# Group variance in a fused RWKV and experts kernel: one full-precision product, or two one-pass products of split squares

## The edit

The squares are written three times by ScalarE instead of two: `sq` in fp32, `sq_hi` rounded to fp32r, and the copy `yc`. A subtraction on VectorE, `square_low`, makes `sq_lo` = `sq` - `sq_hi` in fp32r. The variance is the sum of two products with the block matrix, now held in fp32r. In the chunks it stands behind the product from the state; its `square_low` stands behind the masks of the next chunk. That of the last chunk stands at the head of VectorE's next body, and its product later within the next item's value projection. `sq_hi` has one buffer, so its writer waits for the variance before. A few small tiles are moved or share storage to make room.

```diff
             def variance(b, c):
-                pe.wait_ge(s_sq, b.at(8, 2 * c + 2))
-                pe.matmul(LOW[c % 2][:], blk, sq[:, c % 2, :], start=True, stop=True).then_inc(s_var, 1)
+                pe.wait_ge(s_sq, b.at(12, 3 * c + 3))
+                pe.wait_ge(s_sqlo, b.at(4, c + 1))
+                pe.matmul(LOW[c % 2][:], blk[:], sq_hi[:], start=True, stop=False)
+                pe.matmul(LOW[c % 2][:], blk[:], sq_lo[:, c % 2, :], start=False, stop=True).then_inc(s_var, 1)
...
-                        if (b - 1).exists() and (tt, m) == (1, 3):
+                        if (b - 1).exists() and (tt, m) == (2, 1):
                             variance(b - 1, KT - 1)
...
                     if c > 0:
-                        variance(b, c - 1)
                         state_ready(b, c)
                     state_product(b, c)
                     if c > 0:
                         from_state(b, c)
+                        variance(b, c - 1)
...
                 act.activation(sq[:, c % 2, :], LOW[c % 2][:], ACT.Square).then_inc(s_sq, 1)
+                wait(act, s_var, b.at(4, c))
+                act.activation(sq_hi[:], LOW[c % 2][:], ACT.Square).then_inc(s_sq, 1)
                 act.activation(yc[:, c % 2, :], LOW[c % 2][:], ACT.Copy).then_inc(s_sq, 1)
...
+            def square_low(b, c):
+                dve.wait_ge(s_sq, b.at(12, 3 * c + 2))
+                dve.tensor_tensor(sq_lo[:, c % 2, :], sq[:, c % 2, :], sq_hi[:].bitcast(F32), ALU.subtract).then_inc(s_sqlo, 1)
...
                 now, before, last = b.exists(), (b - 1).exists(), (b - 2).exists()
                 lap = last and now
+                if before:
+                    square_low(b - 1, KT - 1)
                 if now:
                     mixed_tile(b, 4)
...
                         mask(b, c, i)
                         if i == 0 and c < KT - 1:
                             k_decay(b, c)
+                    if c > 0:
+                        square_low(b, c - 1)
                     if c < KT - 1:
                         state_step(b, c)
```

More of the change, by code:

```diff
@@ L43 @@
 EXP_LN, GELU = "natural_log_exp_and_others", "gelu_and_others"
-C_ID, C_TRI, C_BLK = (128 * i for i in range(3))
-C_TAIL = 3 * 128
+C_ID, C_TRI = (128 * i for i in range(2))
+C_TAIL = 2 * 128
 C_PRI = C_TAIL + 1
@@ L52 @@
 CW = C_TRASH + 2 * KT
-C_LAG, C_GT, C_Q = (128 * i for i in range(3))
+C_LAG, C_GT, C_Q, C_BLK = (128 * i for i in range(4))
 def shape_constants():
@@ L60, in shape_constants @@
     one = np.ones((P, 1))
-    parts = [p == q, p < q, p // N == q // N,
+    parts = [p == q, p < q,
              P - 1 - p, one * (E - np.arange(E)), one * (CAP * np.arange(E)), B * T + KT * p + r,
              B * T + KT * p + r + 1, B * T + CAP + KT * p + r + 1,
-             np.maximum(q - p - 1, 0), q > p, q + 0 * p]
+             np.maximum(q - p - 1, 0), q > p, q + 0 * p, p // N == q // N]
     out = np.concatenate([np.asarray(x, np.float32) for x in parts], axis=1)
-    assert out.shape == (P, CW + 3 * 128)
+    assert out.shape == (P, CW + 4 * 128)
     return out
@@ L120, in build @@
         eps = sb("eps", [P, 1])
+        blk = sb("blk", [P, P], F32R)
         maa_sb = sb("maa_sb", [P, 4, KT])
@@ L132, in build @@
         subj_sb = sb("subj_sb", [1, B], I32)
-        lg = sb("lg", [P, 8, KT, E])
-        rs = sb("rs", [P, 12, KT])
+        lg = sb("lg", [P, 7, KT, E])
+        rs = sb("rs", [P, 8, KT])
         cnt = sb("cnt", [P, E])
@@ L139, in build @@
         b1_sb = sb("b1_sb", [P, E, KT])
-        tok_f = sb("tok_f", [P, 2, KT])
-        tok_i = sb("tok_i", [P, 2, KT], I32)
-        gate_e = sb("gate_e", [P, 2, KT])
         p_hi = sb_a("p_hi", [P, 4, KT, D], F32R)
@@ L172, in build @@
         yc = sb_a("yc", [P, 2, D])
+        with ExitStack() as overlaid:
+            sq_lo = overlaid.enter_context(nc.sbuf_tensor("sq_lo", [P, 2, D], F32R))
         sq = sb_a("sq", [P, 2, D])
+        sq_hi = sb_a("sq_hi", [P, D], F32R)
         x1h = sb_a("x1h", [P, KT + 2, D])
@@ L188, in build @@
         lq_alt = hs_flat[:, 2 * D:4 * D].rearrange("p (n t) -> p n t", n=2)
-        table_cst = yc[:, 0, 0:3 * P]
+        table_cst = yc[:, 0, 0:4 * P]
         vmean = sq[:, 0, 0:KT * H].rearrange("p (k h) -> p k h", k=KT)
@@ L207, in build @@
         b2_sb = sb_e("b2_sb", [P, 2, D])
+        tok_f = sb_e("tok_f", [P, 2, KT])
+        tok_i = sb_e("tok_i", [P, 2, KT], I32)
+        gate_e = sb_e("gate_e", [P, 2, KT])
         experts_memory.close()
@@ L214, in build @@
         tri = cst[:, C_TRI:C_TRI + P]
-        blk = cst[:, C_BLK:C_BLK + P]
         s_cst = sem("s_cst")
@@ L253, in build @@
         s_sq = sem("s_sq")
+        s_sqlo = sem("s_sqlo")
+        s_blk = sem("s_blk")
         s_ln = sem("s_ln")
@@ L404, in _ @@
             sp.dma_start(cst[:], consts[:, 0:CW]).then_inc(s_cst, 16)
-            sp.dma_start(table_cst, consts[:, CW:CW + 3 * P]).then_inc(s_cst, 16)
+            sp.dma_start(table_cst, consts[:, CW:CW + 4 * P]).then_inc(s_cst, 16)
             sp.dma_start(rate_h[:, 1, :], decay_heads.to_broadcast([P, H])).then_inc(s_cst, 16)
@@ L779, in _ @@
             pe.wait_ge(s_init, 2)
+            pe.wait_ge(s_blk, 1)
             attention_bodies(body)
@@ L859, in _ @@
             act.activation(wpow[:], rate_p[:, 1, :], ACT.Exp, scale=float(P)).then_inc(s_exp, 1)
+            act.activation(blk[:], table_cst[:, C_BLK:C_BLK + P], ACT.Copy).then_inc(s_blk, 1)
             def h_evac(b, m, src):
@@ L1266, in after @@
                     dve.wait_ge(s_rt, b.at(NR, k))
-                L, S_, X_, EQ, CA, MK, PO, W_ = (lg[:, i, :, :] for i in range(8))
+                L, S_, X_, EQ, CA, MK, PO = (lg[:, i, :, :] for i in range(7))
+                W_ = CA
                 mx, cm, se, gate, pn, en, keep, slot = (rs[:, i, :] for i in range(8))
```

## What the kernel has to compute

```python
y = ys.transpose(1, 2, 0, 3, 4).reshape(Bv, H, Tv, N)      # H = 16 heads, N = 32
y = y.transpose(0, 2, 1, 3)
mean = y.mean(axis=-1, keepdims=True)
var = y.var(axis=-1, keepdims=True)
yn = (y - mean) / jnp.sqrt(var + EPS)
yn = yn * ln_w.reshape(1, 1, H, N) + ln_b.reshape(1, 1, H, N)
yn = yn.reshape(Bv, Tv, C)
out = yn * g @ Wo.T
```

## Where the time went without the edit

| | |
|---|---|
| median of 3 runs | 1062.44 us (1062.34 to 1062.61) |
| profiled execution: time, span | 1065.61 us, 1063.8 us |
| TensorE (PE) busy | 971.2 us, 91% of the span |
| VectorE (DVE) busy | 720.2 us, 68% |
| ScalarE (ACT) busy | 502.3 us, 47% |
| GpSimd (POOL) busy | 137.8 us, 13% |
| the variance's products (L680) | 64 instructions, 34.0 us, mean 614 ns, 3.8 us idle before them |
| the squares (L1088) | 32 instructions, 19.0 us, mean 593 ns |
| chain that ended last | PE 63%, DVE 15%, ACT 8%, DMA 7%, issue 4% |

### One profiled run, no edit

One profiled execution on the slowest core, in us unless ns is written; L12 is line 12 of the kernel. 1 busy time (PEld: TensorE's weight loads), 2 busy tenths in 40 slices (PEclk: granted clock), 3 DMA queues, 4 the chain that ended last, 5 costly groups with the idle time before them and its releaser, 6 DMA issues.

```text
span 1063.8 us, 18239 instructions
## 1 busy us (share of the span) xinstructions
PE 971.2 (91%) x7232; PEld 736.2 (69%) x7232; DVE 720.2 (68%) x1441; ACT 502.3 (47%) x807; POOL 137.8 (13%) x106
## 2 busy tenths in 40 slices
PE   6789999999999999999999999999777399999993
PEld 2666786678677767776785777678556388888783
DVE  2784763795879488767938894886798556474642
ACT  3853762573366348336633753473353044444430
POOL 0003010000200010020002000100302303252422
PEclk9899999999999999999999999999877589999997
DMA  7008404002300410140033004102511354857643
GB/s 267 29 15 315 189 1 140 2 1 80 139 2 1 167 54 1 56 153 13 1 99 122 1 18 162 42 1 97 201 41 59 127 211 90 247 119 224 147 65 39
DMA packets 38978, 99.32 MB, mean 93 GB/s; under 512 B 5890, under 2 KB 6146, under 8 KB 34802
## 3 DMA queue, kind: packets, MB, share of 16 engines
q1 hardware_dynamic: 30034, 70.82, 19.6%
q0 software_dynamic: 8864, 27.40, 9.9%
HBM read 58.23 MB, written 35.78 MB: 88 GB/s over the span
## 4 chain that ended last, share of the span: by engine, by line
PE 63%; DVE 15%; ACT 8%; DMA 7%; issue 4%; SPq 1%; POOL 0%; ACTq 0%; DVEq 0%; POOLq 0%
PE bank L487 14%; PE bank L489 13%; PE bank L488 13%; PE bank L496 8%; PE bank L579 3%; DMA xw<-in_wcond 3%; PE bank L672 2%; PE bank L613 2%; PE bank L658 2%; ACT mix_hi L891 2%; DVE mixed_even L1182 2%; ACT mixed_even L881 2%; DMA w_raw<-in_w 2%; DMA b_sb<-in_b 1%; PE bank L680 1%
## 5 line engine op out<-in xcount | busy, mean ns | idle before, releaser
L487 PE MATMUL bank<-mix_hi,p_hi 128*128 128x512 f32 x384 | 156.0, 406 | 17.6 <-DVE mix_lo L1188 13.0
L489 PE MATMUL bank<-mix_hi,p_lo 128*128 128x512 f32 x384 | 150.5, 392 | 0.0
L488 PE MATMUL bank<-mix_lo,p_hi 128*128 128x512 f32 x384 | 150.2, 391 | 0.0
L496 PE MATMUL bank<-xw 128*128 128x512 f32 x224 | 104.8, 605 | 3.7 <-DMA xw<-in_wcond 3.7
L1606 POOL TENSOR_TENSOR rdec<-kr,rpow 128x512 f32<-128x512 f32 x24 | 31.3, 1330 | 552.3 <-PE bank L579 467.1
L487 PEld LDWEIGHTS bank<-mix_hi,p_hi 128*128 128x128 f32 x384 | 72.6, 189 | 36.0 <-DVE mix_lo L1188 18.0
L1338 DVE TENSOR_TENSOR att<-bank,decay 128x512 f32<-128x512 f32 x128 | 81.3, 681 | 22.1 <-PE bank L613 17.9
L489 PEld LDWEIGHTS bank<-mix_hi,p_lo 128*128 128x128 f32 x384 | 72.4, 188 | 15.7
L488 PEld LDWEIGHTS bank<-mix_lo,p_hi 128*128 128x128 f32 x384 | 72.8, 190 | 12.8
L1656 POOL DMA_INDIRECT out_rows<-res,tok_i x32 | 60.6, 1893 | 147.6 <-DVE res L1554 140.3
L496 PEld LDWEIGHTS bank<-xw 128*128 128x128 f32 x224 | 39.7, 190 | 50.5 <-issue 41.0
(11 more groups left out here) (183 smaller groups left out, 2170.5 us busy)
## 6 DMA issues: line engine op xcount, KB each, us to landing
w_raw<-in_w SPq DMA_DIRECT2D x16, 1024.0 KB, 13.4
slots<-du POOLq DMA_DIRECT2D x8, 1032.0 KB
rows_sb<-slots SPq DMA_DIRECT2D x8, 1032.0 KB, 7.5
xw<-in_x SPq DMA_DIRECT2D x32, 256.0 KB, 3.1
xw<-in_wcond SPq DMA_DIRECT2D x32, 256.0 KB, 3.7
x1h<-in_x SPq DMA_DIRECT2D x8, 1024.0 KB, 4.9
out_rows<-x1h SPq DMA_DIRECT2D x8, 1024.0 KB
x1h<-x1h SPq DMA_DIRECT2D x16, 224.0 KB
```

The source lines that it names most:

```text
L487: pe.matmul(dst, lhs_hi, rhs_hi, start=start, stop=False)
L488: pe.matmul(dst, lhs_hi, rhs_lo, start=False, stop=False)
L489: return pe.matmul(dst, lhs_lo, rhs_hi, start=False, stop=stop)
L496: last = pe.matmul(dst[:], xw[:, 0, r, m * P:(m + 1) * P], xw[:, 1, r, :], start=r == 0, stop=r == KT - 1)
```

## Forecast, written ahead of the run

TensorE was taken to bound most of the kernel, taking turns with VectorE in the chunks. A loss of 2 us for each of eight items, less a little, gave plus 15 us: 1077 us, 8 times in 10 between 1058 and 1090.

## Measured

New time over old: 1.0204, so slower.

The changed kernel took 1084.6 us (median of 4 runs, 1082.4 to 1088.4) against 1062.53 us of the kernel before on the same chip (4 runs, 1062.34 to 1062.7): ratio 1.0204, 95% interval 1.0178 to 1.023. It is slower by about 22 us. The profiled execution of the kernel after has a span of 1080.6 us and is the fastest of its four; 16.8 us of the loss can be seen in it.

What follows compares the result with a forecast made beforehand.

Steps and rivals of the forecast that it cites:

- the chain it gave: In the chunks: late low squares and products, then Ln, Exp and normalisation slip, next masks and decayed keys too.
- The one subtraction was on the path: Added subtraction on VectorE, about 0.65 us, claimed to be on the path since VectorE runs nearly without a gap.
- the slip of 1.6 us in the second chunk: Second chunk: masks end at 573.22, Ln starts at about 574.6 instead of 572.98, the normalisation slips by about 1.6 us.
- One activation of 0.6 us, not on the path: Added third activation on ScalarE, 0.6 us, claimed not to be on the path.
- 13 us over the 32 variances, if nothing else moves: TensorE's variance as two fp32r products holds it 0.46 us, not 0.86: 0.40 us less each, 13 us in all.
- with the shorter variances already in it: The 2.4 us delay at the last chunk already counts the shorter variance products of 0.46 us.
- the other side: Masks and Exp have more slack in most items, the subtraction hides, most of 13 us stays: about 1051 us; faster 0.2.
- 2.4 us later at the last chunk: An item's last chunk: product from the scores begins at about 592.9 instead of 590.46, 2.4 us later.
- 2 us for an item: Loss taken for each of eight items, less a little, giving plus 15 us.
- The fourth variance's 0.4 us: Fourth variance gives 0.4 us back; its subtraction, ahead of the next item's mixing on VectorE, takes about as much.
- The first item and the last ones have other slack: These items differ in slack, so 2 us for each of eight items, less a little, was taken.
- The price of the subtraction: One subtraction on VectorE was priced at about 0.65 us, as a mask takes 0.63.

## Review

### Why the prediction was right, and where it was not

**Which way, and how much.** The prediction was slower, by 15 us, 1077 us with a range from 1058 to 1090. It came out slower by 22 us, 1084.6 us. The direction and the chain it gave hold: late variance, late Ln and Exp, late normalisation, late masks, and a last chunk whose product from the scores comes later. Several terms of its sum do not.

**The main cause.** In the chunks TensorE and VectorE wait for each other in turn, and the change makes the variance late. So ScalarE's Exp is late, and VectorE stands idle 31.1 us before the normalisations, waiting for it, instead of 12.9 us; what VectorE does next, and the products that need it, slip as well. Two parts of the change make the variance late. Moving the product behind the state's product, with nothing else changed, cost 1.15% (1076.0 us against 1063.3). The subtraction's place behind four masks is the other: with the subtraction behind the first mask instead, the products where the change has them, the loss was 1.07% instead of 2.04%. With the subtraction left late and the products put back ahead of the state's product, the kernel became slower still, 2.53% (1091.4 us), because the state's product then waits behind them. With both put forward and all the work kept, 0.50% was left. The two causes overlap, so the loss cannot be divided between them in one way. Nor do the idle times add up to it: with the product alone moved, VectorE waited 40.8 us for Exp, more than in the changed kernel, at about half the loss.

**The one subtraction was on the path, as predicted, but it was made to carry the whole slip.** The prediction read the slip of 1.6 us in the second chunk off the end of the masks plus the subtraction, and gave the product's new place no price. The subtraction does come last there: TensorE waits 0.41, 0.93 and 1.28 us for it in the three chunks, and Ln follows the masks' start 1.72 us later than before. Yet the kernel without any subtraction and with the products in their new place still lost 0.91%, and the same kernel with the products ahead gained 0.29%. The two causes lie one on top of the other, which is why the slip was read about right from one of them.

**"One activation of 0.6 us, not on the path" failed.** The third activation stands ahead of ScalarE's part of the next item's mixing, for which VectorE waits. In the kernel without low squares and with the products ahead, ScalarE came to the last chunk's squares 0.53 us sooner after the item's first scores than before, ran three activations instead of two, and began its part of the mixing only 0.05 us sooner; VectorE waited 1.38 us for it instead of 0.89 us. In the changed kernel VectorE waits 0.41 us at the same place. This is read from the traces; no kernel without the third activation was run.

**"13 us over the 32 variances, if nothing else moves" failed as a gain.** The shorter product is real: a chunk of TensorE shrank by up to 0.40 us. But leaving the subtraction out, with the products inside the chunks back where they were, brought only 3 us in all. The key projection of an item, where TensorE waits for VectorE, came 50.42 us after the item's first scores before and 50.39 us then. The gain is in the prediction's sum as "with the shorter variances already in it", so it did not push the number far; it did price the other side wrongly, at 1051 us. No version run here got below 1057 us in any run.

**The size of the steady item came out right, in part by luck.** The prediction had 2.4 us later at the last chunk and 2 us for an item; measured were 2.7 us over the second to fourth chunk ((9.00 + 9.38 + 10.16) less (8.66 + 8.58 + 8.62)) and 2.1 us for an item. But the sum had no term for GpSimd. In the third to seventh item the late normalisation of the third chunk meets GpSimd's product of r and its decay and takes 2.09 to 2.16 us; in the first two items it misses it and takes 1.14 us. The kernel after, a normalisation of the second item:

```profile
190.72 1.14 DVE L1396 SCALAR_TENSOR_TENSOR yc<-yc,lnwb,sq 128x128 f32<-128x128 f32 x4 [2.40 <-ACT sq L1107]
```

The third chunk takes 9.36 to 9.43 us where they meet, and 8.40 and 8.42 us where they do not. Before the change they met in the first two items alone, and the third chunk took 8.58 or 8.59 us in every item, so that the meeting cost nothing. By these figures it is about 0.95 us in each of five items, nearly half of what a steady item lost; this is an estimate from the traces, as no run took GpSimd's product out of the way. The fourth variance's 0.4 us was to be eaten by its subtraction; it stayed (projections 63.66 us against 64.01).

**"The first item and the last ones have other slack" was mis-sized.** The first two items did lose less (1.4 and 0.6 us). The last one lost more, not less: 3.3 us in its chunks, and 5.2 us with the move alone, in an execution 4.5 us above the median. There VectorE has the Laplacian between the chunks, so that TensorE waits for the decayed keys. Before, the variance ran inside that wait, and Exp was ready early; the kernel before, and then the one after, in the last item:

```profile
763.87 1.13 PE L680 MATMUL bank<-sq,cst 128*128 128x512 f32 x2 [1.21 <-ACT yc L1089]
...
767.62 0.46 PE L635 MATMUL bank<-v_sb,kdec 128*32 128x32 f32 x32 [2.62 <-DVE kdec L1344]
...
769.71 2.15 DVE L1379 SCALAR_TENSOR_TENSOR yc<-yc,lnwb,sq 128x128 f32<-128x128 f32 x4
```
```profile
780.03 0.66 PE L640 MATMUL bank<-v_sb,kdec 128*32 128x32 f32 x32 [4.28 <-DVE kdec L1361]
780.62 1.93 PE L663 MATMUL bank<-rdec,state 32*32 32x128 f32 x32
782.48 0.80 PE L686 MATMUL bank<-sq_hi,blk 128*128 128x512 f32 x1
...
784.95 1.14 DVE L1396 SCALAR_TENSOR_TENSOR yc<-yc,lnwb,sq 128x128 f32<-128x128 f32 x4 [2.15 <-ACT sq L1107]
```

The variance filled a hole of TensorE's; behind the state's product it leaves the hole empty, and VectorE pays 2.15 us for it. The new place is not the only thing that empties the hole. The subtraction stands behind the Laplacian in VectorE's order, whether after the first mask or after the fourth: with the subtraction and the products both put forward, TensorE waited 4.87 and 5.39 us for the low squares, and the last item's chunks took 31.60 us. Only without a subtraction and with the products ahead were they back at 28.83 us, against 28.49 us before.

**The price of the subtraction was right.** It was taken as 0.65 us from the masks. In the trace one lasts 0.68 us, and the next operation starts 0.6 us after it. The Trainium skill, "VectorE: DVE Perf Modes", section "The TRN2 errata", gives (N+151)/0.96 ns for an fp32 `tensor_tensor` add, 691 ns at N = 512; the trace agrees, with 0.68 us for this subtraction. Put forward, it is cheap only where the products are late anyway: there the early subtraction cost 0.16% over none, which is within the intervals; with the products ahead it cost 0.79%.

**What stays open.** The profiled execution of the kernel after is its fastest; the others are 1.4 to 6 us longer, and where is not in a trace. What the third activation costs in all, and what the meeting with GpSimd's product costs, was read from traces and not tested by taking either away.

### What to carry to other kernels

When two engines take turns, follow a result to its last consumer before moving its producer: the variance looked free to move on TensorE, but VectorE waited for it two steps further on. A product that fills the wait before another product can cost nothing where it stands, as in the last item here; behind that product it delays its own consumers and the hole stays. Split an operand on a busy engine only if its low part can be made before the long work of the next step, and check first whether the engine you relieve sets the length of the loop: 13 us of TensorE time, taken off with one more activation put on ScalarE, were worth 3 us here. Look also at what a late operation will run beside: nearly half of a steady item's loss appeared where a late normalisation met GpSimd's product.

### What the runs showed of the hardware

The granted clock falls in the holes of the last item, and what follows them runs at the lower level. The kernel after, busy time of each engine in short stretches, and the granted clock:

```profile
core 0: us, PE busy (x) PEld busy (x) DVE busy (x) ACT busy (x) POOL busy (x), PEclk, DMA share, GB/s
776.00:780.00 4.00, 0.00 (x0) 0.00 (x1) 3.89 (x7) 1.39 (x3) 3.39 (x3) 0.93 0.64 244
780.00:783.00 3.00, 2.97 (x65) 2.41 (x66) 2.77 (x6) 0.00 (x0) 1.24 (x3) 0.50 0.47 179
783.00:787.00 4.00, 3.23 (x70) 2.21 (x68) 2.05 (x7) 2.73 (x5) 1.01 (x1) 0.97 0.02 4
787.00:792.00 5.00, 0.00 (x0) 0.00 (x0) 4.89 (x10) 0.87 (x2) 0.00 (x0) 0.80 0.00 0
792.00:796.00 4.00, 3.55 (x66) 2.41 (x66) 2.90 (x6) 0.00 (x0) 0.00 (x0) 0.50 0.02 4
```

TensorE did nothing from 776 to 780 and from 787 to 792; then the clock was 0.50, which is 1.2 GHz, and the 32 products from the state took 1.93 us instead of 1.07 us in a steady item. So the product behind the idle time took 0.9 us more than one at full clock. It is not new with the change: in the last item of the kernel before, the same product took 1.33 and 1.73 us. That TensorE has a lower level, to which it falls when idle, is also what the Trainium skill says, "TensorE: Matmul & The Clock Gate", section "What's actually happening"; the rows at 0.50 agree.

VectorE's normalisation takes longer beside GpSimd's product. In the kernel after, four normalisations that begin at 583.94 beside GpSimd's product of r and its decay took 2.10 us; those at 593.31, with GpSimd idle, took 1.14 us. In the first seven items of the kernels before and after it is the same each time: 2.09 to 2.16 us where the two meet, 1.13 to 1.16 us where they do not. So a normalisation that slips can meet, or miss, such a product.
